# A graph-network layer on one core: block 0 run next to its ranks, nine rounds of sorting in place of eight, two engines that load the last pages, and no work for empty node columns

## The diff under test

- Start: VectorE counts the first round's buckets before it makes other constants; TensorE runs layer 1 and layer 2 of blocks 0, 1 and 2 in iterations -4 to 0 next to their ranks, and VectorE takes their results in iterations -3, -1 and 1. The work on slots, page constants and node ids of later blocks moves behind that (ids in four parts, at iterations 0, 6, 7, 8).
- Rounds: `(16, 40, 65, 75, 70, 50, 40, 35)` become `(12, 24, 60, 85, 67, 50, 40, 31, 22)`, with 2n + 48 pages for n blocks in place of 2n + 50: 1214 pages in place of 1182, and 450 zero pages in place of 400. The zeroing of page 0 moves from the start to each round's first iteration.
- Pages: at most 3.75 pages an iteration before the tail, with what is left over carried on; a round's pages begin 10 iterations after it in place of 12. 162 pages lie in the tail (160 before). From the tail on, one-hots of the round before the last alternate between ScalarE and VectorE (3 of 4 on ScalarE before); those of the last round are shared 3:3:2 by GpSimd, ScalarE and VectorE. In the last round ScalarE issues every fourth group of four page loads. Page slots go from 18 to 20.
- VectorE takes the one-hots of a page tile by tile, between the additions of pages.
- Node stage: the last group works on its 1 column with nodes in place of 4.

```diff
-ROUNDS = (16, 40, 65, 75, 70, 50, 40, 35)
+ROUNDS = (12, 24, 60, 85, 67, 50, 40, 31, 22)
-ROUND_PAGES = [n * BLOCK // PAGE + -(-BUCKETS // 2) * 2 for n in ROUNDS]
+ROUND_PAGES = [(n * BLOCK + BUCKETS * (PAGE - 1)) // PAGE // 2 * 2 for n in ROUNDS]
-HIST_SLOTS = 6
-PAGE_SLOTS = 18
+HIST_SLOTS = 8
+PAGE_SLOTS = 20
-SETTLE = 12
+SETTLE = 10
-FULL_PACE = 3.6
+FULL_PACE = 3.75
+LATER_IDS = {0: (ROUNDS[0], FIRST[3]), 6: (FIRST[3], 200), 7: (200, 300), 8: (300, BLOCKS)}
+EARLY_LAYER1 = {1: -4, 2: -2}
+EARLY_LAYER2 = {0: -4, 1: -2, 2: 0}
+EARLY_TAKE = {0: -3, 1: -1, 2: 1}
+SLOTS_FROM = 0
+LATE_BIAS = 9
+LAST_MAKERS = (BY_POOL, BY_ACT, BY_DVE, BY_POOL, BY_ACT, BY_DVE, BY_POOL, BY_ACT)
 def maker(q):
     if q >= FIRST_PAGE[LAST]:
-        return (BY_ACT, BY_DVE, BY_POOL)[q % 3]
+        return LAST_MAKERS[q % len(LAST_MAKERS)]
+    if q >= BEFORE_TAIL:
+        return (BY_ACT, BY_DVE)[q % 2]
     return BY_DVE if page_round(q) >= DVE_HELPS_FROM and q % 4 == 3 else BY_ACT
+def loader(q):
+    j = q - FIRST_PAGE[LAST]
+    return BY_ACT if j >= 0 and j // 4 % 4 == 3 else BY_SP
+def paced_pages():
+    at, q, credit = {}, 0, 0.0
+    for i in range(TAIL):
+        written = [r for r in range(LAST) if FIRST[r + 1] + SETTLE <= i]
+        if written:
+            r = written[-1]
+            end = FIRST_PAGE[r + 1]
+            credit += min(FULL_PACE, (end - q) / max(FIRST[r + 2] + SETTLE - i, 1))
+            count = min(int(credit / 2 + 1e-6) * 2, end - q)
+            credit -= count
+            if count:
+                at[i] = list(range(q, q + count))
+            q += count
...
+        def load_page(eng, kind, q, starts, first):
...
+            if first:
+                until(eng, slots_made, r + 1)
+                for b in range(max(FIRST[r + 1] - ROW_SLOTS, 0), FIRST[r + 1]):
+                    used(eng, scattered, b, 16 * TPB)
+                eng.wait_ge(pads_in[r], 16 * (BUCKETS + 1))
...
-                until(sp, page_summed, q - PAGE_SLOTS + 1)
+                until(eng, page_summed, min(q + 4, FIRST_PAGE[r + 1]) - PAGE_SLOTS)
@@ SyncE
-            for r in range(len(ROUNDS)):
-                zero_page(r)
             for i in range(ITERATIONS):
+                if i in FIRST[:-1]:
+                    zero_page(FIRST.index(i))
...
                 for q in PAGES_AT.get(i + LOAD_LEAD, []):
-                    load_page(q)
+                    if loader(q) == BY_SP:
+                        load_page(sp, SP, q, page_starts, q in FIRST_PAGE)
@@ ScalarE
+                for q in PAGES_AT.get(i + PLACE_LEAD + 1, []):
+                    if loader(q) == BY_ACT:
+                        load_page(act, ACTIVATION, q, page_starts, q == FIRST_LOAD_BY_ACT)
@@ TensorE
             for i in range(-RANK_LEAD, ITERATIONS):
-                if 1 <= i + 2 < BLOCKS:
+                if i + 2 not in EARLY_LAYER1 and 1 <= i + 2 < BLOCKS:
                     layer1(i + 2)
...
-                if 0 <= i + 1 < BLOCKS:
+                if i + 1 not in EARLY_LAYER2 and 0 <= i + 1 < BLOCKS:
                     layer2(i + 1)
...
                 if i + RANK_LEAD < BLOCKS:
                     rank(i + RANK_LEAD)
+                for b in range(len(EARLY_LAYER2)):
+                    if EARLY_LAYER2[b] == i:
+                        layer2(b)
+                    if EARLY_LAYER1.get(b + 1) == i:
+                        layer1(b + 1)
@@ VectorE, start
-            dve.wait_ge(src_in[0], 16)
-            work_out_ids(0, FIRST_IDS)
-            dve.wait_ge(consts_made, POOL_CONSTS)
+            dve.wait_ge(iota_made, 1)
...
+            dve.wait_ge(src_in[0], 16)
+            work_out_ids(0, FIRST_IDS)
             for b in range(FIRST[1]):
                 count_hot(b)
...
             make_hot(0)
+            make_hot(1)
+            make_bias()
+            lay_out(0)
@@ VectorE, loop
-                if i == 0:
-                    dve.wait_ge(src_in[1], 16)
-                    work_out_ids(FIRST_IDS, BLOCKS)
...
-                if i == -2:
-                    make_bias()
-                    find_slots(0)
...
+                for b, early in EARLY_TAKE.items():
+                    if early == i:
+                        set_place(b)
+                        take_h2(b)
+                if i not in EARLY_TAKE and 0 <= i < BLOCKS:
                     take_h2(i)
...
-                for q in hots[1:]:
-                    make_hot_place(q)
+                for hot_at in hots:
+                    make_hot_place(*hot_at)
@@ node stage, as in all of its operations
+        def columns(s):
+            return min(TPB, BUCKETS - s.n * TPB)
...
-            op.tensor_tensor(y[2][q], scaled2[:], xb[:, s.n * TPB:(s.n + 1) * TPB, :], ALU.add)
+            op.tensor_tensor(y[2][q][:, 0:n], scaled2[:, 0:n], xb[:, s.n * TPB:s.n * TPB + n, :], ALU.add)
```

More of the change, by code:

```diff
@@ L12 @@
 SP = mybir.EngineType.SP
+ACTIVATION = mybir.EngineType.Activation
 P = 128
@@ L48 @@
 assert PAGE == 1 << PAGE_SHIFT
-ROUNDS = (16, 40, 65, 75, 70, 50, 40, 35)
+ROUNDS = (12, 24, 60, 85, 67, 50, 40, 31, 22)
 assert sum(ROUNDS) == BLOCKS
 FIRST = [sum(ROUNDS[:r]) for r in range(len(ROUNDS) + 1)]
-ROUND_PAGES = [n * BLOCK // PAGE + -(-BUCKETS // 2) * 2 for n in ROUNDS]
+ROUND_PAGES = [(n * BLOCK + BUCKETS * (PAGE - 1)) // PAGE // 2 * 2 for n in ROUNDS]
+assert all(g + 1 > (n * BLOCK + BUCKETS * (PAGE - 1)) // PAGE for g, n in zip(ROUND_PAGES, ROUNDS))
 SLOT_COLS = 2
@@ L133, in merged @@
     return at
-HIST_AT = merged(*(spread(range(FIRST[r + 1], FIRST[r + 2]), FIRST[r], FIRST[r + 1] - HIST_MARGIN)
-                   for r in range(len(ROUNDS) - 1)))
+HIST_AT = merged(spread(range(FIRST[1], FIRST[2]), SLOTS_FROM + 1, FIRST[1] - RANK_LEAD - 3),
+                 *(spread(range(FIRST[r + 1], FIRST[r + 2]), FIRST[r], FIRST[r + 1] - HIST_MARGIN)
+                   for r in range(1, len(ROUNDS) - 1)))
 TAIL_PAGES = 4
@@ L142 @@
 TAIL = BLOCKS + 2
[L143 to L148, removed]
+def paced_pages():
[11 more added lines that the diff above has]
+            q += count
+    q_tail = q
+    for k, q in enumerate(range(q_tail, PAGES, TAIL_PAGES)):
+        at[TAIL + k] = list(range(q, min(q + TAIL_PAGES, PAGES)))
+    return at, q_tail
+PAGES_AT, BEFORE_TAIL = paced_pages()
+assert BEFORE_TAIL <= FIRST_PAGE[LAST]
+FIRST_LOAD_BY_ACT = next(q for q in range(PAGES) if loader(q) == BY_ACT)
 ITERATIONS = max(PAGES_AT) + 2
@@ L152 @@
                    for r in range(len(ROUNDS))))
+assert all(r > 0 or i > SLOTS_FROM for i in PADS_AT for r, c in PADS_AT[i])
 assert [q for i in sorted(PAGES_AT) for q in PAGES_AT[i]] == list(range(PAGES))
@@ L411, in third_input @@
             apart(eng)
-            op.tensor_tensor(y[2][q], scaled2[:], xb[:, s.n * TPB:(s.n + 1) * TPB, :], ALU.add).then_inc(y_made[2][q], 1)
+            op.tensor_tensor(y[2][q][:, 0:n], scaled2[:, 0:n], xb[:, s.n * TPB:s.n * TPB + n, :], ALU.add).then_inc(y_made[2][q], 1)
+        def load_page(eng, kind, q, starts, first):
+            r = page_round(q)
+            j = q - FIRST_PAGE[r]
+            if first:
[3 more added lines that the diff above has]
+                eng.wait_ge(pads_in[r], 16 * (BUCKETS + 1))
+            if j % 4 == 0:
+                count = min(4, ROUND_PAGES[r] - j)
+                _, found = nc.values_load_multi_w_load_instructions(
+                    slot_from_i[r % SLOT_RINGS][0:1, j:j + count], engines=[kind], min_val=0, max_val=BUFFER_ROWS[r] - PAGE,
+                    skip_runtime_bounds_check_because="a page lies before the last bucket's gap")
+                starts.update({q + k: start for k, start in enumerate(found)})
+                until(eng, page_summed, min(q + 4, FIRST_PAGE[r + 1]) - PAGE_SLOTS)
+            eng.dma_start(page_in[q % PAGE_SLOTS],
+                          buffers[r][bass.ds(starts.pop(q), PAGE), :].rearrange("(p t) f -> p t f", t=PAGE_TILES)
+                          ).then_inc(page_ready[q % PAGE_SLOTS], 16)
         block = ctx.enter_context(nc.Block())
@@ L441, in _ @@
             page_starts = {}
[L443 to L456, removed]
-                until(sp, page_summed, q - PAGE_SLOTS + 1)
-                sp.dma_start(page_in[q % PAGE_SLOTS],
-                             buffers[r][bass.ds(page_starts.pop(q), PAGE), :].rearrange("(p t) f -> p t f", t=PAGE_TILES)
-                             ).then_inc(page_ready[q % PAGE_SLOTS], 16)
             def load_node_weights():
@@ L586, in _ @@
             nc.scalar.activation(first_root[:], eps[:], ACT.Sqrt)
[L587 removed]
+            until(act, dve_consts, EARLY_CONSTS)
             nc.scalar.mul(node_sums[:], one[:, 0:1].unsqueeze(2).to_broadcast([P, CPP, SUMMED]), 0.0).then_inc(sums_zeroed, 1)
             act.wait_ge(weights_in, 16 * WEIGHTS)
+            page_starts = {}
             for i in range(-2, ITERATIONS):
+                if i == FIRST[1]:
+                    until(act, dve_consts, DVE_CONSTS)
                 if i + 2 < BLOCKS:
@@ L630, in normalize @@
```

(79 more changed lines are left out.)

54 lines of the change are left out of this document (33 added, 21 removed).

## The program it belongs to

```python
src_idx = edge_idx[0]
m = jax.nn.relu(h_E @ W1_w.T + W1_b)
m = jax.nn.relu(m @ W2_w.T + W2_b)
m = m @ W3_w.T + W3_b
dh = jax.ops.segment_sum(m, src_idx, num_segments=h_V.shape[0]) / SCALE
h = _layernorm(h_V + dh, ln1_g, ln1_b)
dh2 = jax.nn.relu(h @ d1_w.T + d1_b) @ d2_w.T + d2_b
x = _layernorm(x + _layernorm(h + dh2, ln2_g, ln2_b))
```

## The kernel as it stood

| | |
|---|---|
| time, median of 3 runs | 2283.01 us (2279.02 to 2286.18) |
| profiled execution: time / span | 2283.51 us / 2281.8 us |
| TensorE busy | 1941.4 us (85%) |
| GpSimd busy | 1616.9 us (71%) |
| VectorE busy | 1466.6 us (64%) |
| ScalarE busy | 1409.9 us (62%) |
| indirect DMAs on GpSimd (L524) | 1564, mean 973 ns, with 0.30 us of issue before most |
| page loads / zero pages (SyncE) | 1182 / 400 of 132 KB |
| DMA over the span | 536.68 MB, mean 235 GB/s |

### Its profile

How to read it: one execution, slowest core, us unless ns; L and a number is a source line. 1 busy time by engine, 2 the same in 40 slices (tenths; PEclk the granted TensorE clock), 3 DMA queues, 4 the chain that set the end, 5 groups by cost and what they waited for, 6 DMA issues and landing times.

```text
span 2281.8 us, 47800 instructions
## 1 busy us (share of the span) xinstructions
PE 1941.4 (85%) x11355; PEld 1418.3 (62%) x11355; DVE 1466.6 (64%) x5385; ACT 1409.9 (62%) x3452; POOL 1616.9 (71%) x1697
## 2 busy tenths in 40 slices
PE   7678887878888888888888889889999889888896
PEld 3345565656556566656666666667677667667675
DVE  7556565556555556555666666677777676656795
ACT  2125655655566566656555656667677677787597
POOL 3777777777777777777777777777777767756243
PEclk9999999999999999999999999999999999999998
DMA  8678877887687887878888879989899889977201
GB/s 265 212 228 245 240 227 230 238 235 221 212 242 234 232 252 237 240 214 256 248 254 250 262 241 305 286 266 284 263 300 305 272 251 311 293 221 208 68 25 38
DMA packets 338179, 536.68 MB, mean 235 GB/s; under 512 B 57136, under 2 KB 259888, under 8 KB 337904
## 3 DMA queue, kind: packets, MB, share of 16 engines
q1 hardware_dynamic: 232128, 224.90, 33.4%
q10 hardware_dynamic: 55728, 202.92, 31.5%
q0 software_dynamic: 50048, 105.80, 13.0%
HBM read 370.22 MB, written 163.18 MB: 234 GB/s over the span
## 4 chain that ended last, share of the span: by engine, by line
PE 24%; DMA 23%; POOL 22%; issue 16%; DVE 11%; ACT 1%; DVEq 1%; SPq 0%; ACTq 0%; POOLq 0%
DMA bucket_rows<-rows_sb,dest 22%; POOL bucket_rows L524 22%; PE sum_ps L707 10%; PE h_ps L683 7%; PE h_ps L692 4%; DVE rows_sb L955 2%; DVE dest L906 1%; DVE rows_sb L911 1%; DVE stats L1013 1%; PE h_ps L779 1%; DMA pages_sb<-bucket_rows 1%; PE h_ps L770 1%; DVE node_sums L935 1%; DVE hist_hot L824 1%; DVE chosen L902 1%
## 5 line engine op out<-in xcount | busy, mean ns | idle before, releaser
L524 POOL DMA_INDIRECT bucket_rows<-rows_sb,dest x1564 | 1521.6, 973 | 516.5 <-issue 415.0
L707 PE MATMUL sum_ps<-pages_sb,places_sb 128*128 128x130 f32 x4728 | 714.7, 287 | 74.0 <-DVE node_sums L935 54.1
L683 PE MATMUL h_ps<-edge_in,weights_sb 128*128 128x512 f32 x1564 | 765.8, 613 | 0.2 <-DMA edge_in<-edges_t 0.2
L563 ACT ACTIVATE h<-h_ps,weights_sb 128x512 f32<-128x512 f32 x391 | 268.6, 687 | 777.1 <-PE h_ps L683 774.9
L707 PEld LDWEIGHTS sum_ps<-pages_sb,places_sb 128*128 128x128 f32 x4728 | 625.8, 197 | 189.8 <-issue 186.8
L574 ACT ACTIVATE apart_sq<-iota_p,pages_sb 128x128 f32<-128x128 f32 x1870 | 635.5, 388 | 20.0 <-DMA pages_sb<-bucket_rows 17.0
L935 DVE TENSOR_TENSOR node_sums<-node_sums,sum_ps 128x130 f32 x1182 | 338.9, 287 | 243.9 <-PE sum_ps L707 215.1
L578 ACT ACTIVATE places_sb<-apart_sq,one 128x256 f32<-128x256 f32 x935 | 474.9, 508 | 30.4
L906 DVE TENSOR_REDUCE dest<-chosen 128x4 int32<-128x196 f32 x391 | 139.5, 357 | 515.9 <-DMA bucket_rows<-rows_sb,dest 509.7
L692 PE MATMUL h_ps<-weights_sb,h 128*128 128x128 f32 x3128 | 439.2, 286 | 33.7 <-DVE rows_sb L955 32.2
L692 PEld LDWEIGHTS h_ps<-weights_sb,h 128*128 128x128 f32 x3128 | 402.7, 201 | 47.3 <-ACT h L563 28.5
(11 more groups left out here) (103 smaller groups left out, 907.2 us busy)
## 6 DMA issues: line engine op xcount, KB each, us to landing
edge_in<-edges_t ACTq DMA_DIRECT2D x387, 512.0 KB
pages_sb<-bucket_rows SPq DMA_DIRECT2D x1182, 132.0 KB
bucket_rows<-zeros SPq DMA_DIRECT2D x400, 132.0 KB
bucket_rows<-rows_sb,dest POOLq DMA_INDIRECT x1564
x_sb<-x SPq DMA_DIRECT2D x6, 512.0 KB, 5.8
edge_in<-edges_t SPq DMA_DIRECT2D x4, 512.0 KB
out<-places_sb SPq DMA_DIRECT2D x7, 256.0 KB, 2.0
out<-normed SPq DMA_DIRECT2D x6, 256.0 KB, 2.0
```

Of the source, the lines that this page charges most:

```text
L524: pool.indirect_dma_start(buffers[round_of(b)], bass.IndirectOffsetOnAxis(ap=dest[b % ROW_SLOTS][:, t:t + 1], axis=0), edge_rows[b % ROW_S ...
L563: nc.scalar.activation(h1[b % 2][:], h1_ps[b % 2][:], ACT.Relu, bias=b1_sb[:, 0:1]).then_inc(h1_ready, 1)
L683: mm = nc.tensor.matmul(h1_ps[b % 2][:], w1_sb[:, k, :], edge_in[b % SLOTS][:, k, :], start=(k == 0), stop=(k == KC - 1))
L707: mm = nc.tensor.matmul(page_ps(q), hot_place[q % PLACE_SLOTS][:, t, :], page_in[q % PAGE_SLOTS][:, t, 0:SUMMED], start=(t == 0), stop=(t ...
```

## Timing with the edit

New time over old: 0.9926, so faster.

| | before | after |
|---|---|---|
| time, median of 4 runs | 2283.64 us (2279.02 to 2286.18) | 2265.74 us (2263.80 to 2268.82) |
| ratio, with 95% interval | | 0.9926 (0.9911 to 0.9940) |
| span of the profiled execution | 2281.8 us | 2267.1 us |
| DMA over the span | 536.68 MB | 547.62 MB |

The kernel is 17.9 us faster by the medians; the two profiled spans differ by 14.7 us. Four stages make up a span, and their lengths can be read from single rows: the first scatter, the last scatter, the operation `counts`, which waits for the last addition of a page, and the end.

What follows compares the result with a forecast made beforehand. The prediction took GpSimd's 1564 indirect DMAs to set the pace from first to last scatter, so an earlier first scatter moves the whole stage. Its sum was 2283 - 14 + 5 - 4 - 6 = 2264 us, range 2252 to 2276 us.

Steps and rivals of the forecast that it cites:

- The start: Before the first scatter: moving it from 32.2 us to 15 to 17 us was to give minus 14 us.
- the other engines' cost: From first to last scatter: GpSimd sets the pace, so the other engines cost only some 30 us.
- The late rounds: Late scatter stage: denser zero pages in the last and first rounds were to cost plus 5 us for both.
- a full DMA to late scatters: Late rounds: DMA already full, share 1.00 at 317 GB/s; zero pages add about 31 GB/s over 90 us; plus 5 us.
- The tail: After the last scatter: less TensorE idling and ScalarE limit, against 70 pages ahead of the last round, not 40: minus 4 us.
- Alternating one-hots and a second loader take away part of both: Tail: both are TensorE's 9.4 us idle and, ahead of that, ScalarE's limit, 19.41 of 20 us; within minus 4 us.
- The node stage: Last of 13 groups drains with a quarter of its work; only steps where it is nearly alone count: minus 6 us.
- The way forecast for a slower kernel: Last two rounds: starved loads and scatters cost 27 us, early blocks return half the start: 2293 us; chance of slower 0.05.

## Review

### Why the prediction held in its total, and where its terms were wrong

The forecast was 2264 us, 19 us less than before; 2265.7 us was measured, 17.9 us less. The main cause of the gain is the earlier start of the scatters, as forecast: the kernel before with the new start alone already took 2267.6 us against 2281.2 (ratio 0.9946, 12.3 us). But two of the four terms had the wrong sign, and they offset each other: that the total came within 2 us of the forecast is luck.

1. **The start** (forecast 14 us off) was right in mechanism and size. GpSimd needs 1.26 us per indirect DMA back to back and waits for hardly anything from 60 us on, so the stage moves with its first scatter. (The forecast put the other engines' cost there at some 30 us; 2009 us less 1564 DMAs of 1.26 us leave 38. Nothing hangs on it.) The first scatter went from 32.2 to 14.9 us. Behind it the changed kernel has gaps of 1.3, 4.0 and 1.3 us ahead of blocks 2, 3 and 6, the longest ahead of the first block that is not run early, so not all of the lead is kept: with the old order of layers and takes put back into the changed kernel the first scatter came 12.9 us later but the last only 8.0, and the time rose by 6.6 us by the ratios. The new start alone, in the kernel before, brought the last scatter forward by 14.7 us against a second trace of it, and was worth 12.3 us by the times.

2. **The late rounds** (forecast 5 us more, from denser zero pages against a DMA share of 1.00) was wrong in sign. The step that failed is the one from a full DMA to late scatters. With 11 MB more to move, and at a DMA share of 0.91 to 1.03, GpSimd is busy 38 of every 50 us of 1800 to 2000 us, as in the quiet stages, so edge loads and scatters both came in time. It was the old schedule of page work in the late rounds that lost time here: between 1800 and 1850 us three traces with it lose 9, 3 and 4 us of GpSimd's time, five with the new one none. Little of that is left over the whole stage: from the first to the last scatter the changed kernel took 2001.9 us, and three variants with its early start 1998.6 to 2000.4, against 2002.1 us for the old schedule with the new start. So this term is a gain of 0 to 4 us in place of a loss of 5. What in the old schedule loses the time stays open; it is not the sizes of the rounds. With eight rounds put back into the changed kernel the time was 2264.0 us (ratio 0.9941, not distinguishable from 0.9926), so the round sizes themselves neither cost nor brought more than the some 5 us that can be told.

3. **The tail** (forecast 4 us less) was the serious miss: from the last scatter to the last addition of a page it grew from 96 to 111 us, and to 105 and 109 us in two more traces of the same tail. The step that failed is that "Alternating one-hots and a second loader take away part of both" limits, TensorE's idle time and ScalarE's load. It put a gain on the second loader and did not ask when ScalarE would issue its share. ScalarE does so one iteration before it makes the one-hots of those same pages, and behind one-hots of its own in its program: it waits for TensorE to free the slots, issues, and then stands for 3 to 4.7 us until its own loads land, when SyncE's loads of the next ten pages are already under way. GpSimd waits for the same pages. ScalarE's waits for page loads rose to 27.1 us, and every 16 pages (13.2 us) TensorE had a gap of 2 to 3 us. With all loads issued by SyncE again, and nothing else changed, those waits were 10.3 us, the tail 92.1 us and the kernel 2249.8 us against 2279.4 (ratio 0.9876 in place of 0.9926, 11 us with some 5 us of uncertainty). So the change gave back some 11 us that it need not have. That the rest of its edits to the tail brought about 4 us (92 against 96 us) rests on one trace, and tails of the same code differ by 6 us: it is not shown. Says the Trainium skill, "Trainium Kernel Development and Optimization", Key Constraints: DMAs from several issuing engines share the same 16 DMA engines, and issuing from several saves only the sequencer's issue time. The traces agree that no DMA bandwidth was won: with the second loader the DMA share of the tail was 0.59, with one 0.69. What they add is the price of the late issue.

4. **The node stage** (forecast 6 us less) was right: from the last addition to the end 145.7, 146.5, 145.9 and 145.9 us in the four traces with four columns in the last group, 139.3, 138.1, 140.9 and 139.6 with one.

In the two profiled executions the stages sum exactly: the first scatter comes 17.3 us earlier, the stretch to the last scatter is 6.1 us shorter, the tail 15.2 us longer and the node stage 6.4 us shorter, 14.7 us less in all. Against the second trace of the kernel before the stretch to the last scatter is 1.0 us longer and the total only 8.5 us less. Executions of one kernel differ by up to 9 us and the ratios have intervals of some 3 to 4 us, so no finer split of the 17.9 us is claimed.

The way forecast for a slower kernel, starved edge loads in the last two rounds, did not occur in any trace: no engine waited for an edge load in the late rounds. The total came out right because the late rounds, priced at 5 us of loss, brought 0 to 4 us, and this stood against a loss that was not foreseen, some 11 us from the second loader.

### What to carry to other kernels

Find the engine whose back-to-back stream fills the main stage, and move its first instruction forward; then read the gaps behind it, since the second and third block must come in time too. Before a second engine is given part of the loads, look at what stands between its issue and its own use of them: an engine that issues a load shortly before it waits for it shows the whole time from issue to landing (here 2.9 to 3.5 us in the two cycles that were followed) to everything behind it. A DMA share of 1.00 says that the DMA engines are busy, not that somebody waits (here GpSimd did not): look for the wait. Two single traces of one kernel can differ by more than the stage that is in question, so read a stage in several of them.

### What the runs showed of the hardware

- Indirect DMAs from GpSimd took 0.96 us and 0.30 us of issue each at a DMA share of 0.74 and of 1.03 alike: GpSimd was busy 38 of 50 us in nearly every stretch from 100 to 2000 us, in all eight traces but for the loss of three of them behind 1800 us.
- The granted TensorE clock of the tail fell behind each long gap. The trace of the changed kernel has six stretches at the lower level (0.5, 1.2 GHz) in its tail, which begin within 1.6 us of the end of a gap of 1.8 to 3.1 us; with one loader, where no gap was longer than 1.62 us, there is none. In the windows that follow such gaps the clock was 0.76, a mix of 1.2 and 2.4 GHz, and 1.00 in between:
```profile
2084.00:2090.00 6.00, 3.74 (x29) 3.18 (x27) 3.62 (x14) 1.64 (x5) 2.36 (x5) 1.00 0.72 214
2090.00:2097.00 7.00, 6.48 (x38) 6.11 (x39) 2.91 (x11) 5.24 (x14) 4.61 (x8) 0.76 0.47 125
2097.00:2104.00 7.00, 3.87 (x30) 3.27 (x28) 3.43 (x13) 2.21 (x6) 2.56 (x5) 1.00 0.65 188
```
  A matmul took 0.171 us of busy time (6.48 over 38) in the slow window and 0.129 in the fast ones. Over the tail 593 records took 89.5 us, 0.151 each, against 0.138 with one loader (79.3 over 576), so by an estimate from these means about 8 of the 19 us by which the two tails differ are the clock, set off by the gaps. The Trainium skill, "TensorE: Matmul & The Clock Gate", Part 1: The HAM clock gate, says that the half rate is the default and activity lifts it; the trace agrees in that the clock was 1.00 in the whole tail once the gaps were gone.
- One profiled execution of the kernel before had 9 us of delay in one stretch where another had 3 us. A difference of 6 us between two single traces proves nothing by itself.
